# Two cross attentions rewritten: queries on partitions, exact maxima, transposed probabilities, no weight folds

**Profiler page.** The page is one execution under the profiler, slowest core; times in us unless marked ns, Lnnn a source line. Parts: engine busy times, 40 slices in busy tenths (PEclk is TensorE's granted clock), DMA queues, the critical chain, the costliest instruction groups (busy, mean ns, idle before and its releaser), DMA issues.

```text
span 116.5 us, 2186 instructions; the slowest of 8 cores (110.1 to 116.5 us)
## 1 busy us (share of the span) xinstructions
PE 106.2 (91%) x686; PEld 82.2 (71%) x686; DVE 57.1 (49%) x179; ACT 47.5 (41%) x101; POOL 29.7 (26%) x36
## 2 busy tenths in 40 slices
PE   4863999899999999998999979999999997989980
PEld 1453765887797899958999829949545877974670
DVE  3543174286665413446987254845552683234232
ACT  2205163645465743286772000889111424630110
POOL 0221081200000000159984069923011000002010
PEclk9995558999999999999999999988888888888885
DMA  2899699999999400000000000000000000000000
GB/s 59 113 268 194 186 358 350 323 311 321 365 332 349 194 6 0 0 0 6 0 3 0 0 0 8 0 0 0 0 0 0 6 0 3 0 0 0 6 0 23
DMA packets 2875, 11.01 MB, mean 95 GB/s; under 512 B 440, under 2 KB 1456, under 8 KB 2224
## 3 DMA queue, kind: packets, MB, share of 16 engines
q1 hardware_dynamic: 2720, 10.79, 30.4%
q10 hardware_dynamic: 144, 0.09, 0.3%
HBM read 10.81 MB, written 0.07 MB: 93 GB/s over the span
## 4 chain that ended last, share of the span: by engine, by line
PE 80%; DMA 6%; DVE 4%; issue 3%; SPq 2%; POOLq 1%; POOL 0%; DVEq 0%; ACT 0%; ACTq 0%
PE psum L325 44%; DMA xat_sb<-xat 6%; PE psum L551 5%; PE psum L496 5%; PE psum L549 5%; PE psum L480 3%; PE psum L669 3%; PE psum L570 2%; PE psum L345 2%; PE psum L734 2%; PE psum L527 2%; PE psum L339 1%; PE psum L562 1%; SPq L294 1%; PE psum L468 1%
## 5 line engine op out<-in xcount | busy, mean ns | idle before, releaser
L325 PE MATMUL psum<-warm_b 128*128 128x512 bf16 (+1 forms) x69 | 20.2, 437 | 1.9 <-DVE warm_b L830 1.5
L325 PEld LDWEIGHTS psum<-warm_b 128*128 128x128 bf16 x69 | 7.4, 110 | 9.8 <-issue 8.6
L1325 POOL TENSOR_TENSOR rstd<-ag,half_n 128x1 f32<-128x1 f32 x6 | 3.3, 555 | 42.4 <-DVE ag L809 42.4
L551 PE MATMUL psum<-v_l,p_l 128*128 128x65 f32 x48 | 9.7, 286 | 0.0
L549 PE MATMUL psum<-v_c,p_c 120*128 120x65 f32 x48 | 9.2, 276 | 0.0
L919 DVE TENSOR_REDUCE nmax<-psum 128x4 f32<-128x992 f32 x6 | 7.1, 1190 | 3.4 <-PE psum L480 3.3
L325 PE MATMUL psum<-hT,moe_sb 128*128 128x128 f32 (+1 forms) x68 | 8.3, 278 | 0.0
L549 PEld LDWEIGHTS psum<-v_c,p_c 120*128 120x128 f32 x48 | 8.0, 201 | 0.4
L325 PEld LDWEIGHTS psum<-hT,moe_sb 128*128 128x128 f32 (+1 forms) x68 | 7.8, 189 | 0.1
L551 PEld LDWEIGHTS psum<-v_l,p_l 128*128 128x128 f32 x48 | 7.7, 202 | 0.0
L1145 ACT ACT_TABLE_LOAD x5 | 6.4, 1283 | 2.3 <-DVE v L841 2.3
(11 more groups left out here) (231 smaller groups left out, 229.6 us busy)
## 6 DMA issues: line engine op xcount, KB each, us to landing
xat_sb<-xat SPq DMA_DIRECT2D x4, 512.0 KB, 10.3
ret_sb<-ret SPq DMA_DIRECT2D x1, 2048.0 KB, 26.0
xat_sb<-xat SPq DMA_DIRECT2D x1, 1280.0 KB, 13.6
down_sb<-down SPq DMA_DIRECT2D x1, 1152.0 KB, 21.1
moe_sb<-moe SPq DMA_DIRECT2D x1, 1104.0 KB, 15.9
moe_sb<-moe SPq DMA_DIRECT2D x1, 1024.0 KB, 17.9
rows_sb<-rows SPq DMA_DIRECT2D x1, 632.0 KB, 12.5
ffn_sb<-ffn SPq DMA_DIRECT2D x1, 512.0 KB, 12.2
```

The source lines that it names most:

```text
L325: return mm(out, w, m, start=True, stop=True)
L551: last = mm(out, p_l[u % 2][:, at:at + S], v_l[a][:, 4 * u + j, :], start=False, stop=True, skip_group_check=True)
```

**Old kernel.**

| | before |
|---|---|
| median of 3 runs (lowest to highest) | 115.25 us (114.97 to 115.34) |
| span of the profiled execution, slowest core (core 3) | 116.5 us |
| spans of the 8 cores | 110.1 to 116.5 us |
| TensorE matmul (PE) busy, core 3 | 106.2 us, 91% |
| TensorE weight loads (PEld) | 82.2 us, 71% |
| VectorE (DVE) | 57.1 us, 49% |
| ScalarE (ACT) | 47.5 us, 41% |
| GpSimd (POOL) | 29.7 us, 26% |
| chain that ended last, by engine | PE 80%, DMA 6%, DVE 4% |
| median span of cores 0 to 3, and their granted clock | 115.0 us, 0.935 |
| median span of cores 4 to 7, and their granted clock | 111.8 us, 0.995 |

**Computes.**

```python
xn = layer_norm(ctx, g_x, b_x)            # 120 rows
ln = layer_norm(_layernorm(x), g_l, b_l)  # 128 rows
q = heads(ln @ Wq) * 64 ** -0.5
k = concat([heads(xn @ Wk), heads(ln @ Wk)])   # 248 keys
v = concat([heads(xn @ Wv), heads(ln @ Wv)])
sim = where(mask, q @ k.T, -max)          # mask on the 120 context keys
out = softmax(sim) @ v                    # per head 128 x 248 and 248 x 64
out = layer_norm(concat_heads(out) @ Wout, g_o, b_o)
```

**Modification.** The folds, the reduced-precision splits of the queries and the guard go. Queries and keys are projected plainly, in full float32. Scores are computed once, with queries on partitions and 248 keys along the free side; VectorE takes exact maxima, ScalarE takes one exponential per head with the maximum as bias and the row sum accumulated, VectorE multiplies the probabilities with the reciprocal sum, TensorE transposes them, and both engines evict the transposed halves. `weigh` then takes the values (64 columns a head) as stationary operand and the transposed probabilities as moving one, the two heads of a pair writing the two halves of the output's partitions, so that the output needs no transpose. The keys of the context for the first attention are now computed in the linear attention's stage (`context_keys`). The first attention's weights are loaded in the order k, v, q (before: half of q and k, v, the other half of q and k), and the mask is loaded onto 128 partitions.

```diff
-            piece(xat0, xat0_d, XAT0, "q0", "k0", "qk0_in")
+            piece(xat0, xat0_d, XAT0, "k", "k", "k0_in")
             piece(xat0, xat0_d, XAT0, "v", "v", "v0_in")
-            piece(xat0, xat0_d, XAT0, "q1", "k1", "qk1_in")
-            load(mask8[:], mask_d, "mask_in")
-            load(mrow8[:], mask_d.rearrange("k o -> o k"), "mask_in")
+            piece(xat0, xat0_d, XAT0, "q", "q", "q0_in")
+            load(mask8[:], mask_d.rearrange("k o -> o k").to_broadcast([128, S2]), "mask_in")
...
-            folds(0, (0, 1))
-
             pe.wait_ge(s["la_vf"], 1)
             pe.wait_ge(s["la_kf"], 1)
             one(bank(3, D + 1), k_f[:], v_1[:]).then_inc(s["la_kvsum"], 1)
-
-            folds(0, (2, 3))
+            keep_warm(2 * BANK, 6)
...
             pe.wait_ge(s["cx_gain"], 1)
-            pe.wait_ge(s["v0_in"], 16)
-            context_values(0, 7)
+            pe.wait_ge(s["k0_in"], 16)
+            context_keys(0)
+            context_keys(1)
             pe.wait_ge(s["block_in"], 16)
             pe.wait_ge(s["la_o"], 2)
             add_to(bank(0, D), o_T[:], part(lin, LIN, "wo")).then_inc(s["la_out"], 1)
...
+                def scores(u):
...
                     if a == 0:
-                        for h in range(2):
-                            mm(split(bank(h, 2 * KEYS), 2)[:, :, 0:S2], ones_b[:], wide(mrow[:], 2), start=True, stop=False,
-                               skip_group_check=True)
+                        for h, half in enumerate(halves):
+                            mm(split(bank(b + h, 2 * KEYS), 2)[:, :, 0:S2], part_b[half, :], wide(mrow[half, :], 2), start=True,
+                               stop=False, skip_group_check=True)
                     for i in range(2):
                         for h, half in enumerate(halves):
+                            last = mm(bank(b + h)[:, i * KEYS:(i + 1) * KEYS], aq[half, 2 * u + i, :], ak[half, 2 * u + i, :],
+                                      start=(a == 1), stop=True, skip_group_check=True)
                     last.then_inc(s["at_scores"], 1)
...
+                def turn(k):
...
+                    for j in [2 * i + h for i in some for h in range(2)]:
+                        pe.wait_ge(s["at_share"], 4 * n + j + 1)
+                        tr(bank(bc, rows=slice(0, S2))[:, j * S:(j + 1) * S], prob[u % 2][:, j, 0:S2], ident)
+                        last = tr(bank(bl)[:, j * S:(j + 1) * S], prob[u % 2][:, j, S2:KEYS], ident)
+                    last.then_inc(s["at_turned"], 1)
...
+                    for i in some:
+                        for src, v in ((pt_c, v_c), (pt_l, v_l)):
+                            for h, half in enumerate(halves):
+                                j = 2 * i + h
+                                last = mm(bank(b)[half, i * S:(i + 1) * S], v[a][:, 4 * u + j, :],
+                                          src[u % 2][:, j * S:(j + 1) * S], start=(src is pt_c), stop=(src is pt_l),
+                                          skip_group_check=True)
...
+                queries_keys(0)
+                queries_keys(1)
+                scores(0)
                 if a == 0:
+                    queries_keys(2)
+                scores(1)
+                if a == 0:
+                    queries_keys(3)
+                values()
...
+                for k in range(units - 1):
+                    turn(k)
+                    if k:
+                        project(k - 1)
+                    if k + 2 < units:
+                        scores(k + 2)
+                    weigh(k)
+                turn(units - 1)
+                project(units - 2)
+                turn(units)
+                weigh(units - 1)
+                weigh(units)
+                project(units - 1)
+                project(units)
...
-            dve.wait_ge(s["mask_in"], 32)
-            V.tensor_scalar(mrow[:], mrow8[:], -MASKED, MASKED, ALU.mult, ALU.add)
-            V.tensor_scalar(mcol[:], mask8[:], -MASKED, MASKED, ALU.mult, ALU.add).then_inc(s["mask_ok"], 1)
+            dve.wait_ge(s["mask_in"], 16)
+            V.tensor_scalar(mrow[:], mask8[:], -MASKED, MASKED, ALU.mult, ALU.add).then_inc(s["mask_ok"], 1)
...
+                def shares(u):
+
                     n = unit_no(a, u)
+                    for i in range(2):
+                        dve.wait_ge(s["at_exp"], 4 * n + 2 * i + 2)
+                        link(V.reciprocal(rinv[:, n % 2, 2 * i:2 * i + 2], rsum[:, n % 2, 2 * i:2 * i + 2]))
+                        for j in (2 * i, 2 * i + 1):
+                            p = prob[u % 2][:, j, :]
+                            V.tensor_scalar(p, p, rinv[:, n % 2, j:j + 1], None, ALU.mult).then_inc(s["at_share"], 1)
...
+                    for j in [2 * i + h for i in some for h in range(2)]:
+                        i, h = divmod(j, 2)
+                        A(prob[u % 2][:, j, :], bank(b + h)[:, i * KEYS:(i + 1) * KEYS], ACT.Exp, bias=nmax[:, n % 2, j:j + 1],
+                          accum_out=rsum[:, n % 2, j:j + 1]).then_inc(s["at_exp"], 1)
...
+                for u in range(1, units):
+                    exponentials(u, (0,))
+                    context_turned(u - 1)
+                    exponentials(u, (1,))
+                    outputs(u - 1)
+                context_turned(units - 1)
+                context_turned(units)
+                outputs(units - 1)
+                outputs(units)
```

More of the change, by code:

```diff
@@ L198, in layers @@
             return [t[:, 0:h, :] for h in heads]
[L200 to L205, removed]
+        v_c, v_l = layers("v_c", S2, HEADS, HD), layers("v_l", S, HEADS, HD)
+        nmax, rsum, rinv = (sb(n, [128, 2, 4]) for n in ("nmax", "rsum", "rinv"))
+        prob = [sb(f"prob{i}", [S, 4, KEYS]) for i in range(2)]
+        pt_c = [sb(f"pt_c{i}", [S2, 4 * S]) for i in range(2)]
+        pt_l = [sb(f"pt_l{i}", [S, 4 * S]) for i in range(2)]
+        o_t = sb("o_t", [128, PAIRS[0], S])
         kx = [sb(f"kx{i}", [128, PAIRS[1], S2]) for i in range(4)]
@@ L277, in step_no, with steps, turn_banks, out_bank @@
             return a * (UNITS[0] + 1) + u + i
-        TURNS = (((0, (0, 1, 2, 3)), (1, (4, 5)), (3, (6,)), (4, (7,))), ((0, (0, 1)), (1, (2,)), (3, (3,))))
-        def turn_no(a, g):
-            return a * len(TURNS[0]) + g
+        def steps(a):
+            last = UNITS[a] - 1
+            return [(u, (0, 1)) for u in range(last)] + [(last, (0,)), (last, (1,))]
+        def turn_banks(a, u, some):
+            return (0, 1) if some == (1,) else (5, 6)
+        def out_bank(a, u, some):
+            return 3 if some == (1,) else 7
+        QK = ((3, 4), (5, 6), (7, 2), (5, 6))
+        VALUES = ((7, 2), (7,))
+        OUT = 2
         block_ = ctx.enter_context(nc.Block())
@@ L410, in _, with context_keys @@
             one(bank(2, S), kv_b[:, 0:D], q_f[:]).then_inc(s["la_num"], 1)
+            def context_keys(i):
+                for p in range(4):
+                    last = one(bank(5 + i)[:, p * S2:(p + 1) * S2], part(xat0, XAT0, "k", (4 * i + p) * 128, 128), c0T[:])
+                last.then_inc(s["cx_k0"], 1)
             def context_values(i, b):
@@ L448, in values @@
                     pe.wait_ge(s["h_lo"], a + 1)
-                    for i in range(units // 2):
+                    if a == 0:
+                        pe.wait_ge(s["at_q_out"], 3)
+                        pe.wait_ge(s["at_k_out"], 3)
+                    for i, b in enumerate(VALUES[a]):
                         pe.wait_ge(s["wv_lo"], 2 * a + i + 1)
                         columns_ = slice(i * BANK, (i + 1) * BANK)
-                        thrice(bank(6 + i), (h_hi, h_lo), (wv_hi[:, columns_], wv_lo[:, columns_])).then_inc(s["at_v"], 1)
@@ L482, in guard @@
[L482 to L507, removed]
-                    for i in range(2):
-                        p = 2 * u + i
-                        for h, half in enumerate(halves):
-                            mm(bank(b + h, rows=slice(0, S2))[:, i * S:(i + 1) * S], ak[half, p, 0:S2],
-                               aq[half, p, :], start=(i == 0), stop=False, skip_group_check=True)
-                        for h, half in enumerate(halves):
-                            mm(bank(b + h)[:, (2 + i) * S:(3 + i) * S], ak[half, p, S2:KEYS], aq[half, p, :],
-                               start=False, stop=False, skip_group_check=True)
-                    if u + 1 < units:
-                        guard(u + 1)
@@ L519, in take_off @@
-                def take_off(u):
-                    n, b = unit_no(a, u), 2 + 2 * (u % 2)
-                    pe.wait_ge(s["at_diag"], n + 1)
-                    for h in range(2):
-                        m = diag[u % 2][:].rearrange("p h q -> p (h q)")
-                        if a == 0:
-                            keys = (S2, S)[h]
-                            last = mm(bank(b + h, rows=slice(0, keys)), ones_r[:, 0:keys], m, start=False, stop=True,
-                                      skip_group_check=True)
-                        else:
```

(185 more changed lines are left out.)

234 lines of the change are left out of this document (65 added, 169 removed).

**Estimate beforehand.** The prediction took TensorE to set the first cross attention's time (busy 26.20 of 26.20 us). It summed 4.5 us there, 1 in the second and 1.5 ahead of them to 7 us less: 108.3 us, range 104.8 to 112.5.

**Outcome.** Run time went up by 1.9%.

The changed kernel takes 117.5 us (median; 116.97 and up) where the kernel before takes 115.1 us: a ratio of 1.0192, interval 1.0154 to 1.0231, so 1.9% slower. The ratio is the changed kernel's time over that of the kernel before, with a 95% interval. The profiled execution took 117.47 us and its spans run from 111.7 to 115.8 us. Medians here are over all executions, while the ratios leave out those that lay over 1.5% above the kernel's fastest or had one die lagging at a lower clock, such as one of 125.49 us in which the four cores of one die had mean clocks of 0.81 to 0.83.

A forecast was written before the change was run, and what follows sets the result against it.

The forecast's parts named there:

- Ahead of the attentions, 1.5 us less expected: Before the first cross attention: keys and values summed at once, 1 to 2.5 us counted of nearly 4 possible, given the mask wait.
- gaps inside the attentions: Both cross attentions: less TensorE load may spare clock lost late in the kernel, or gaps may lower it; no size given.
- The first attention, 4 to 5 us less expected: First cross attention: TensorE no longer full, units behind a start of about 8 us, 21 to 22.5 us in all.
- the 19 to 22 counted: First cross attention: TensorE's summed work was to fall from 26 to about 19 to 22 us.
- The 3.5 to 4 us counted for a unit of four heads: First cross attention: estimated time per unit for VectorE and ScalarE, covering reduction, exponentials, multiplications and evictions.
- The start of about 8 us: First cross attention: the stretch of about 8 us counted ahead of its units.
- the strongest way to the slower side: Attention units: TensorE waits for VectorE's shares, holding back next scores; about 6 us a unit, 118 us; slower given 0.07.
- The second attention, 1 us less expected: Second cross attention: only two units, chain mostly exposed, 0.5 to 1.5 us less expected.

**Why the prediction was wrong.**

The prediction was 108.3 us, range 104.8 to 112.5, faster with a chance of 0.91; the kernel took 117.5 us and is 1.9% slower. Two things have to be told apart: why it came out slower, and why the large gain that was counted on never came.

The main cause of the slower time is the wait for the mask that VectorE takes ahead of the first cross attention's norm. The mask lands at 17.30 us on the slowest core, 4.45 us after VectorE is ready. TensorE is idle for 4.05 us behind it, and its clock then stands at 0.50 for 4 us. With that wait moved behind the norm, and nothing else, the kernel took 114.06 us, 1.0% under the kernel before. With the wait left and TensorE kept busy through it by products whose result is not used, it took 115.77 us. So of the 3.4 us about half, by the ratios rather more, is the low clock, and the rest is the late start; the split is rough. The clock follows what the Trainium skill states (TensorE: Matmul & The Clock Gate, Part 1): the gate is set by "how busy the PE has been recently". The trace agrees, with 0.50 behind the idle stretch and 1.00 when the stretch was filled.

But even with that wait moved the kernel was 5.8 us above the prediction. What failed there is the first attention's sum.

**Ahead of the attentions, 1.5 us less expected.** The mechanism was seen: TensorE no longer stands before the folds, and keys and values are summed at 9.98 us instead of 12.50. That the mask would eat part of the gain was seen too. The size was wrong: h, the normed and transposed tokens from which the first attention starts, came at 20.23 us on the slowest core against 20.60 on core 6 of the kernel before, 0.37 us earlier and not 1 to 2.5.

**The clock was given no term.** The prediction named gaps inside the attentions as a danger. The costly gap lay ahead of them: in the kernel before, the values of the context and the folds had filled TensorE's time while VectorE did the norm, and now the folds (products of two weights) were gone, the values were done at 15.46 us, and the mask held the norm back. From h to the output norm the slowest core took 29.44 us, 2.55 us more than the 26.89 us at a clock of 1.00.

**The first attention, 4 to 5 us less expected.** This is the step that failed most. At a clock of 1.00 it takes 26.9 us from h to the output norm against 27.8: 0.9 us less. TensorE's work did fall, from 26.2 us busy to 22.6 in a window of 26.1 (with the mask's wait moved, at a clock of 1.00), a little above the 19 to 22 counted. The 3.5 to 4 us counted for a unit of four heads fit VectorE's own work, 1.19 + 0.31 + 1.22 + 0.69 = 3.4 us for maxima, reciprocals, products and eviction. The start of about 8 us was right too (8.1 us behind h on a core at the full clock). The mistake was to take the fuller engine's work as the length of a unit. On that core the four units took 4.39, 5.00, 3.61 and 4.49 us, 17.5 us in all for the 14 to 16 counted. Even the sum was made too low: 8 and four times 3.5 to 4 are 22 to 24 us, not 21 to 22.5. The engines wait for each other once a unit: TensorE takes the next scores only behind this unit's transposes, and VectorE divides this unit's probabilities by their sum only behind the maxima of those scores. This was named as the strongest way to the slower side, priced at 6 us a unit; it came at up to 5.0. Taking scores and maxima earlier, and nothing else, won 1.05 us of the attention. Leaving out the division by the sum, with the mask's wait moved, won 2.5 us. So the vector work in series is the larger part, and the order the smaller.

**The second attention, 1 us less expected.** It takes 0.88 us more at the full clock, 15.82 us against 14.94, and 17.1 us on two cores whose clock fell to 0.50 in its middle. With two units its chain is exposed, as the prediction said. What it left out is that the chain grew: exponentials, division, transposes, eviction, weighing and output eviction follow one another. Without the division it was still 15.47 us, longer than before, so the division is not the main reason there. Which of the other links is was not tried.

**Not foreseen: the experts, 0.52 us more.** The stage takes 15.18 to 15.21 us on all cores for 14.66 before, though none of its own work was rewritten. In the trace one of VectorE's small instructions on the experts' weights starts 0.27 us later behind the stage's h and takes 0.58 us for 0.23. GpSimd works on the ternary thresholds beside it, but it starts on them 2.80 us behind h in both kernels, so that it works there does not by itself explain the difference. Without the division the stage took 14.66 us again, with GpSimd at 2.80 us as before. The cause stays open.

Set together for the slowest core: -0.4 for the start, +1.6 for the first attention (of which the low clock +2.5), +0.5 for the experts, +0.9 for the second attention, in all +2.6 us.

**What to carry to other kernels.**

When work is taken off a full engine, its time is not the saving: follow one unit round all engines in program order and add up that round, for it may be half as long again as the work of the fullest engine (5.0 us for 3.4 here). Look at what stood in the gaps before it is removed, since work off the critical path may have kept TensorE's clock up; and put a wait for a late load behind everything that does not need it, which was worth 3.4 us here: 117.5 us became 114.06.

**What the runs showed of the hardware.**

- Weighing a unit with 64 value columns as weights, the two heads of a pair writing the two halves of the output's partitions, took 1.10 us at the full clock for eight float32 products. The old form, 128 columns of weights and 65 moving, took 1.73 us in the chain before (32.94 to 34.67 us, eight pieces of 0.17 to 0.22). This gain was not counted on.
- An exponential over 248 columns with its sum is two records, 0.47 us and a read of the accumulator of 0.20 us; they overlap, and the next exponential starts 0.44 to 0.46 us after the last.
- The same idle stretch does not always bring the clock down. In one execution of the changed kernel a core that had waited 2.60 us for the norm began the first attention at 1.00 and another that had waited 2.65 us at 0.50. With the mask's wait moved, the waits were 1.3 to 2.3 us and one of eight cores began at 0.57; in three other kernels, with TensorE's order there unchanged, three, four and seven of eight began at 0.57 to 0.66. Single cores of one execution therefore differ by 1.5 us in this stage alone (28.41 us for 26.89).
- In the kernel before, cores 2 and 3 fell to 0.81 in the retention and stayed there, while cores 0 and 1 of the same die were at 1.00 through the second attention and the feed-forward (8.07 us for the latter, 8.63 on cores 2 and 3). No core of the changed kernel's profiled execution showed it there. The Trainium skill (TensorE: Matmul & The Clock Gate, Part 1) tells of a limiter at 13/16 of the clock, 0.8125, that takes the whole die. The number agrees with this trace, the whole die does not; in one execution of the changed kernel all four cores of a die did have mean clocks of 0.81 to 0.83.
